# Four chained transformer layers on eight cores: layer 0's cross mask added by TensorE, the sums of the chosen weights on ScalarE, a new order of work

## The chip, the cores and the metric

The kernel runs on the 8 cores of one Trainium2 chip, in one launch. Core b takes batch element b with all weights; the cores do not talk to each other. The metric is the device time in microseconds (us) of the slowest core.

## The reference, cut to what matters

Four layers follow each other on x (8, 256, 256), with a conditioning vector and 77 context tokens for each batch element. There are 16 heads of 16 channels in layers 0 to 2. Everything is float32.

```python
# layer 0: adaLN, self-attention with rotary q and k and a 256 x 256 mask, cross-attention with a mask, GELU MLP
s = jnp.einsum('bqhd,bkhd->bhqk', q, k) * scale
s = jnp.where(mask, s, jnp.finfo(s.dtype).min)
a = jax.nn.softmax(s, axis=-1)
cross = _attn(qc, kc, vc, cond_kv_mask[:, None, None, :]).reshape(b, s, d) @ co_W
# layer 1: adaLN, self-attention in windows of 128, cross-attention over the 16 best context tokens, SwiGLU MLP
scores = jnp.einsum('bqhd,bkhd->bhqk', q, k) / jnp.sqrt(jnp.float32(D))
top_s, top_i = jax.lax.top_k(scores, TOPK)          # TOPK = 16 of 77
attn = jax.nn.softmax(top_s, axis=-1)
# layer 2: adaLN, self-attention over 256, cross-attention, GELU MLP
# layer 3: attention over the 77 context tokens, three experts mixed by a router, gate, residual
```

In these inputs every entry of the cross mask of layer 0 is true.

## The kernel before, in words

The 256 tokens of a core are two halves of 128 rows (j = 0 and 1). Both halves go through the same steps. One list, SEQ, holds all steps of all layers, as (layer, name, number, half); it is merged from nine streams (half 0, half 1, the transposes of each half, the value sums of each half, what both halves share, the keep-warm steps, and the top-16 steps of each half) by a string of digits, MERGE. Every engine walks through SEQ in this order and does its own part of each step, so MERGE alone sets the order on every in-order engine. An engine waits with semaphores for what it reads. Below a step is written as layer.name.number.half: 1.sc.5.0 is group 5 of half 0's scores in layer 1.

The steps that matter here:

- st and norm: VectorE's statistics of a half (L1047 to L1051), GpSimd's power for the reciprocal deviation (L535), VectorE's normalised tokens (L1084). T0, T1, T2: TensorE turns them (L661), ScalarE writes them scaled and shifted to hT (L890).
- KP, QP, V, QC, O, M, MO: the projections (TensorE L583 and L718). In layer 0, KM and QR are the rotary steps of keys and queries: VectorE shuffles (L1148), GpSimd multiplies by the sines (L563), VectorE adds (L1152), and ScalarE writes one half of the masked keys.
- su: TensorE's scores of two groups (self L827 and L824, cross L820). A cross group has 4 heads x 77 keys; there are 4 cross groups for each half. In layers 0 and 2 all of the self scores of half 0 need the keys of both halves.
- sc: for one group, VectorE's maximum (function maxima, L1231 with a mask, L1235 without) and ScalarE's exponentials with their sums (L980). In layer 0 the maximum is four or two fused add-and-max instructions (one for each head, with an accumulator read each) and a negation (L1233).
- In layer 1's cross groups sc is top_eight on VectorE (L1249, L1252, L1253): 8 largest of each head, and the rest without them. mr is next_eight on VectorE (L1263, L1266): the next 8. ck is GpSimd's choice: it marks what was taken (L556) and multiplies the exponentials by the marks (L558). cs is sum_chosen: VectorE's sums of the chosen exponentials (L1278).
- tn: TensorE turns a group's probabilities (L845) and an engine copies them (ScalarE L891, VectorE L1296). sv: the products with the values (L870). sp, DS, ho: the reciprocal of the sums, spread and turned, and the division (L1205, L695, L1214). res: gate and residual (L1098, L1104).
- MK: ScalarE makes both additive masks from bytes; it waits for their loads. 0.st.3 and CN: VectorE's normalisation of the context, which waits for the context's load.
- W: a keep-warm step, two 128x128 products of the identity whose result nobody reads (L788, four rows of the profile each). There are 48.

All weights are loaded by SyncE's queue in a fixed order. Three banks take the projections and transposes in turn, four the scores.

## Time and profile before

| | |
|---|---|
| median of 3 runs | 299.96 us (299.29, 299.96, 301.79) |
| the profiled execution | 301.63 us |
| its span on the slowest core (core 6) | 299.8 us |
| spans of the other cores | 294.4 to 298.4 us |
| busy on core 6 | TensorE 269.0, weight loads 219.6, VectorE 183.2, ScalarE 154.1, GpSimd 49.6 us |

The span is from the first to the last instruction of a core; the execution's own time is 1.83 us longer. A busy TensorE is not TensorE at its peak: keep-warm steps count as busy, and so does work at the lower clock.

### The profile page before, as it was taken

To read this page: it belongs to the slowest core of one execution; us is meant where nothing else is said; L and a number is where in the kernel's file an instruction comes from. 1 tells how busy PE (TensorE), PEld (TensorE's weight loads), DVE (VectorE), ACT (ScalarE), POOL (GpSimd) and SP (SyncE) were. 2 spreads that over 40 slices of the span, in tenths; PEclk is the share of its full clock that TensorE was granted. 3 is DMA by queue.
4 is the path that set the end of the run, shared out by engine and by line. 5 is a ranking of instruction groups with operands and counts; after the bars stand their busy time and mean duration, and the time that the engine had idled before them with its cause. 6 is when DMAs were issued, how large, how long until landed. Compare 5 with 4: busy or idle time off the path is not lost. (4 is left out here: it accounts for less than half of the span.)

```text
span 299.8 us, 6364 instructions; the slowest of 8 cores (294.4 to 299.8 us)
## 1 busy us (share of the span) xinstructions
PE 269.0 (90%) x2356; PEld 219.6 (73%) x2356; DVE 183.2 (61%) x713; ACT 154.1 (51%) x574; POOL 49.6 (17%) x82
## 2 busy tenths in 40 slices
PE   3879999976699899867979999899999998999994
PEld 3766667765599776746969989666676587899993
DVE  1276698788723568699986535677758734332414
ACT  1525487358254399415437222499756462564520
POOL 4130100000122101153437012100100112000000
PEclk9996999999979999968599999999999999999999
DMA  6999962007994490000000000995000000000001
GB/s 159 303 313 340 349 222 77 3 1 205 302 338 211 140 414 9 2 1 2 2 0 3 0 2 0 321 382 228 0 2 3 0 2 0 3 0 2 0 0 35
DMA packets 5110, 32.83 MB, mean 109 GB/s; under 512 B 1403, under 2 KB 3032, under 8 KB 3800
## 3 DMA queue, kind: packets, MB, share of 16 engines
q1 hardware_dynamic: 4792, 31.90, 31.4%
q10 hardware_dynamic: 288, 0.53, 0.5%
q8 instruction: 18, 0.29, 0.4%
q14 instruction: 12, 0.10, 0.1%
HBM read 32.16 MB, written 0.27 MB: 108 GB/s over the span
## 5 line engine op out<-in xcount | busy, mean ns | idle before, releaser
L980 ACT ACTIVATE probs<-bank,nmax 128x77 f32<-128x77 f32 (+2 forms) x192 | 68.8, 395 | 32.0 <-DVE nmax L1233 11.7
L845 PEld LDWEIGHTS bank<-ident,probs 128*128 128x128 f32 (+1 forms) x256 | 29.8, 149 | 17.0 <-ACT probs L980 7.5
L845 PE MATMUL bank<-ident,probs 128*128 128x128 f32 (+1 forms) x256 | 38.7, 288 | 3.7 <-ACT probs L980 1.9
L583 PE MATMUL bank<-hT,w_odd 128*128 128x128 f32 x288 | 38.5, 277 | 1.0 <-ACT hT L890 1.0
L535 POOL TENSOR_TENSOR rstd<-ve,mhalf 128x1 f32<-128x1 f32 (+1 forms) x21 | 11.6, 551 | 158.0 <-DVE ve L1051 157.8
L583 PEld LDWEIGHTS bank<-hT,w_odd 128*128 128x128 f32 x288 | 35.2, 192 | 2.3 <-ACT hT L890 2.2
L980 ACT ACTIVATION_READ_ACCUMULATOR probs<-bank,nmax 128x1 f32 x160 | 35.4, 221 | 0.0
L788 PE MATMUL bank<-ident 128*128 128x128 f32 x192 | 33.9, 321 | 0.0
L788 PEld LDWEIGHTS bank<-ident 128*128 128x128 f32 x192 | 29.9, 230 | 3.5 <-issue 2.0
L583 PE MATMUL bank<-hT,w_even 128*128 128x128 f32 x224 | 30.0, 287 | 1.5 <-ACT hT L890 1.3
L583 PEld LDWEIGHTS bank<-hT,w_even 128*128 128x128 f32 x224 | 28.0, 201 | 3.9 <-ACT hT L890 2.2
L1296 DVE COPY probsT<-bank 128x512 f32<-128x512 f32 (+1 forms) x36 | 24.2, 683 | 4.8 <-PE bank L845 4.4
L890 ACT ACTIVATE hT<-bank,mods 128x128 f32<-128x128 f32 x32 | 12.9, 458 | 27.5 <-PE bank L661 27.5
L891 ACT ACTIVATE probsT<-bank 128x512 f32<-128x512 f32 (+1 forms) x28 | 16.9, 612 | 13.8 <-PE bank L845 10.7
L1235 DVE TENSOR_REDUCE nmax<-bank 128x2 f32<-128x512 f32 (+2 forms) x32 | 19.1, 631 | 5.3 <-PE bank L827 3.7
L827 PE MATMUL bank<-KM,kq 32*128 32x512 f32 x64 | 18.3, 680 | 2.0 <-DVE kq L1152 1.4
L1098 DVE TENSOR_TENSOR upd<-bank,gates 128x256 f32<-128x256 f32 x16 | 6.8, 423 | 17.7 <-PE bank L718 12.9
L718 PE MATMUL bank<-w_even,hid 128*128 128x256 f32 x64 | 14.5, 380 | 0.0
L1231 DVE CUSTOM_DVE_ANT_0 bank<-bank,maskS 128x256 f32<-128x256 f32 x32 | 12.9, 446 | 2.5 <-PE bank L827 2.5
L949 ACT ACTIVATE hid<-bank,vec 128x128 f32<-128x128 f32 x32 | 9.1, 368 | 9.9 <-PE bank L583 9.8
L1084 DVE TENSOR_SCALAR xh<-X,mv,rstd 128x256 f32<-128x256 f32 x20 | 9.9, 494 | 6.2 <-POOL rstd L535 6.0
L661 PE MATMUL bank<-ident,xh 128*128 128x128 f32 x40 | 8.8, 303 | 5.3 <-DVE xh L1084 5.3
(186 smaller groups left out, 460.6 us busy)
## 6 DMA issues: line engine op xcount, KB each, us to landing
w_odd<-in_w3a SPq DMA_DIRECT2D x1, 6144.0 KB, 21.9
w_even<-in_w SPq DMA_DIRECT2D x1, 4096.0 KB, 15.2
w_odd<-in_w SPq DMA_DIRECT2D x1, 3072.0 KB, 24.0
w_odd<-in_ada SPq DMA_DIRECT2D x1, 2304.0 KB, 21.3
w_more<-in_w3b SPq DMA_DIRECT2D x1, 2057.0 KB, 28.2
w_even<-in_w SPq DMA_DIRECT2D x1, 2048.0 KB, 30.5
w_odd<-in_w SPq DMA_DIRECT2D x1, 2048.0 KB, 14.1
w_more<-in_ada SPq DMA_DIRECT2D x1, 1792.0 KB, 13.3
```

The lines of the kernel that those rows point to most:

```text
L535: nc.gpsimd.tensor_tensor(rstd[0:rows, k:k + 1], ve[0:rows, k:k + 1], mhalf[0:rows, :], ALU.pow).then_inc(rstd_ready, 1)
L583: last = nc.tensor.matmul(dst, x, y, start=(n == 0), stop=(n == len(pairs) - 1))
L718: last = nc.tensor.matmul(b_[:, 0:D], hid[:, j, k, :], w["m2"][:, k, 0:D], start=(k == 0), stop=(k == HT_N - 1))
L788: nc.tensor.matmul(b_[:, 0:P], ident[:, :], ident[:, :], start=True, stop=True)
L827: last = nc.tensor.matmul(dst, kq[rows, j, CT + c, :], KM[rows, c, :, :], start=True, stop=True)
L845: last = nc.tensor.transpose(b_[0:keys, at:at + P], probs[:, score_slot(scores), src:src + keys], ident[:, :])
L890: ident_ = lambda o, x, **kw: nc.scalar.activation(o, x, ACT.Identity, **kw)
L891: copy_ = lambda o, x, **kw: nc.scalar.activation(o, x, ACT.Copy, **kw)
L980: last = nc.scalar.activation(probs[:, r, x * width:(x + 1) * width], score_bank(t)[:, x * width:(x + 1) * width], ACT.Exp, bias=nmax[:, r ...
L1231: link(nc.vector.tensor_tensor_reduce(sc[:, x, :], sc[:, x, :], m, 1.0, NEG, ALU.add, ALU.max, top1[:, r, x:x + 1]))
L1235: nc.vector.tensor_reduce(nmax[:, r, 0:hg], sc, AX_X, ALU.max, negate=True).then_inc(maxed, 1)
L1296: nc.vector.tensor_copy(probsT[0:keys_, turn_slot(t), 0:w], bank_of(t)[0:keys_, 0:w]).then_inc(emptied["V"], 1)
```

## The change

1. Layer 0's cross scores get their mask from TensorE. Behind each score product a second product is added into the same bank: a stationary row of ones (1x128, in the same rows of the array) by the mask's row, repeated for two heads (1x154). VectorE's part of such a group becomes the one maximum without a mask that layer 2 uses (L1235's kind, 128x308), in place of four fused instructions and a negation. A hidden key is now at -2^127 instead of the lowest float. GpSimd sets the ones at the start.
2. sum_chosen moves from VectorE to ScalarE: one tensor_reduce of 128x308 becomes four copies of 128x77 with an accumulator.
3. ck waits for the mr of its own group by the count of mr steps, not of ck steps; two assertions or waits on such counts are added.
4. MERGE is another string with the same 490 steps.

```diff
-                            last = nc.tensor.matmul(dst, kq[rows, j, CT + c, :], KMc[rows, c, :, :], start=True, stop=True)
+                            last = nc.tensor.matmul(dst, kq[rows, j, CT + c, :], KMc[rows, c, :, :], start=True, stop=l > 0)
+                            if l == 0:
+                                one = slice(32 * r, 32 * r + 1)
+                                last = nc.tensor.matmul(dst, ones[one, :], maskC[one, :].unsqueeze(1).to_broadcast([1, 2, SC]), start=False, stop=True)
...
+                    if l == 0:
+                        pe.wait_ge(masks_ready, 2)
+                        pe.wait_ge(tokens_padded, 4)
...
+            def sum_chosen(t):
+                l, _, n, j = t
+                act.wait_ge(chosen, CHECKED[l, "ck", n, j])
+                wait_nth(act, choice_summed, CHOICE_SUMMED[t] - 1)
+                p = probs[:, score_slot((l, "sc", n, j)), 0:CROSS_HEADS * SC].rearrange("p (h k) -> p h k", h=CROSS_HEADS)
+                for x, (c, quad, u) in enumerate(group_heads(l, n)[1]):
+                    hh = c * HPT + 2 * quad + u
+                    last = copy_(unread[:, x, :], p[:, x, :], accum_out=sums[:, j, hh:hh + 1])
+                last.then_inc(choice_summed, 1)
...
-                if l == 0:
+                if l == 0 and not cross:
...
-                        m = maskC[:, :] if cross else maskS[:, j, :]
-                        link(nc.vector.tensor_tensor_reduce(sc[:, x, :], sc[:, x, :], m, 1.0, NEG, ALU.add, ALU.max, top1[:, r, x:x + 1]))
+                        link(nc.vector.tensor_tensor_reduce(sc[:, x, :], sc[:, x, :], maskS[:, j, :], 1.0, NEG, ALU.add, ALU.max, top1[:, r, x:x + 1]))
...
-            def sum_chosen(t):
...
-                nc.vector.tensor_reduce(of_quad, p.rearrange("p (c u) k -> p c u k", c=CT), AX_X, ALU.add).then_inc(choice_summed, 1)
```

The order of the steps where the two strings differ most (- before, + after, decoded from MERGE):

```
start
- 0.T0.0.0 norm.0.1 W W KP.0.0 MK W st.3 T0.0.1 KM.0.0 W KP.0.1 CN W KM.0.1 QP.0.0 QR.0.0 W V.0.0 W QP.0.1 su.0.0
+ norm.0.1 W W T0.0.0 T0.0.1 KP.0.0 KP.0.1 W W KM.0.0 MK QP.0.0 KM.0.1 st.3 QR.0.0 V.0.0 W W QP.0.1 W CN W su.0.0
layer 0, cross
- T1.0.0 sv.7.1 ho.0.1 QC.0.0 O.0.1 res.0.1 su.4.0 sc.8.0 st.1.1 sc.9.0 su.5.0 GR norm.1.1 tn.8.0 W T1.0.1 W sc.10.0 tn.9.0
  W QC.0.1 sc.11.0 su.4.1 sc.8.1 sc.9.1 su.5.1 sp.1.0 sc.10.1 W tn.10.0 tn.11.0 sc.11.1 DS.1.0 tn.8.1 W tn.9.1 sv.11.0 ho.1.0
+ T1.0.0 ho.0.1 AT O.0.1 res.0.1 QC.0.0 su.4.0 st.1.1 sc.8.0 sc.9.0 GR su.5.0 norm.1.1 W T1.0.1 sc.10.0 tn.8.0 tn.9.0 QC.0.1
  su.4.1 sc.11.0 sc.8.1 sc.9.1 W sp.1.0 su.5.1 tn.10.0 tn.11.0 DS.1.0 sc.10.1 W tn.8.1 tn.9.1 sv.11.0 sc.11.1 ho.1.0
layer 1, self
- sc.2.0 V.0.1 tn.0.0 sc.3.0 su.0.1 tn.1.0 sp.0.0 tn.2.0 KC sc.0.1 tn.3.0 DS.0.0 sc.1.1 su.1.1 sv.3.0 ho.0.0 sc.2.1 O.0.0
+ sc.2.0 V.0.1 sc.3.0 W tn.0.0 tn.1.0 tn.2.0 sp.0.0 su.0.1 DS.0.0 sc.0.1 tn.3.0 sc.1.1 su.1.1 sv.3.0 ho.0.0 KC O.0.0 W sc.2.1
layer 1, cross (top 16)
- sc.4.0 mr.4.0 W sv.3.1 sc.5.0 ck.4.0 ho.0.1 W O.0.1 cs.4.0 mr.5.0 ck.5.0 su.3.0 res.0.1 tn.4.0 W st.1.1 tn.5.0 sc.6.0
  norm.1.1 cs.5.0 W T1.0.1 W mr.6.0 sc.7.0 W QC.0.1 W su.2.1 ck.6.0 cs.6.0 mr.7.0 ck.7.0 tn.6.0 sc.4.1 mr.4.1 W sc.5.1 cs.7.0
  su.3.1 W ck.4.1 W W tn.7.0 W sp.1.0 W DS.1.0 cs.4.1 sv.7.0 mr.5.1 ho.1.0 sc.6.1 O.1.0 ck.5.1 res.1.0 tn.4.1 cs.5.1 st.2.0
  mr.6.1 tn.5.1 W W W ck.6.1 W norm.2.0 T2.0.0 sc.7.1 cs.6.1 W mr.7.1 ck.7.1 W 2.KC tn.6.1 M.0.0 M.1.0 cs.7.1 tn.7.1 sp.1.1
+ sc.4.0 sc.5.0 mr.4.0 ck.4.0 W W W W cs.4.0 su.3.0 sv.3.1 ho.0.1 O.0.1 tn.4.0 mr.5.0 ck.5.0 cs.5.0 res.0.1 st.1.1 W sc.6.0
  W norm.1.1 W W T1.0.1 mr.6.0 W ck.6.0 QC.0.1 W su.2.1 sc.7.0 cs.6.0 W tn.5.0 mr.7.0 ck.7.0 tn.6.0 W sc.4.1 cs.7.0 tn.7.0 W
  mr.4.1 ck.4.1 sc.5.1 W sv.7.0 sp.1.0 DS.1.0 su.3.1 cs.4.1 mr.5.1 ho.1.0 W sc.6.1 O.1.0 ck.5.1 W 2.KC cs.5.1 res.1.0 st.2.0
  W W mr.6.1 tn.4.1 tn.5.1 ck.6.1 W norm.2.0 T2.0.0 cs.6.1 W sc.7.1 mr.7.1 M.0.0 ck.7.1 M.1.0 tn.6.1 cs.7.1 sp.1.1 tn.7.1
```

Behind layer 1's cross stage the two lists differ by steps that change places with a neighbour or two; the last ten steps are the same but for 3.RR.0.0.

## Rows read from the trace of the kernel before

**Rows 1.** The page's slices of core 6's span, busy tenths in 40 slices of 7.5 us.
```profile
PE   3879999976699899867979999899999998999994
DVE  1276698788723568699986535677758734332414
```

**Rows 2.** Busy time of each engine (instructions) in stretches of core 6, with granted clock and DMA.
```profile
60.00:70.00 10.00, 7.29 (x77) 5.58 (x76) 7.80 (x52) 6.67 (x36) 0.55 (x1) 1.00 0.07 18
140.00:150.00 10.00, 8.66 (x53) 7.87 (x52) 9.36 (x60) 4.49 (x16) 3.95 (x5) 0.69 0.01 2
170.00:180.00 10.00, 9.97 (x70) 8.81 (x69) 5.03 (x15) 2.07 (x7) 1.29 (x2) 1.00 0.01 2
```

**Rows 3.** Span and mean granted clock of two cores.
```profile
core 0: 295.8 us, clock 0.969
...
core 6: 299.8 us, clock 0.960
```

**Rows 4.** Timeline of core 6 at the start: start us, us, engine, line, operation.
```profile
13.27 0.72 ACT L890 ACTIVATE maskS<-hid,floor 128x512 f32<-128x512 uint8 x1 [1.84 <-DMA maskCb<-in_mask_C]
...
15.10 0.42 DVE L1047 BATCH_NORM_STATS2 stats<-upd 77x6 f32<-77x256 f32 x1 [4.71 <-DMA upd<-in_ctx]
...
15.88 0.45 DVE L1148 STREAM_SHUFFLE hid<-bank 128x256 f32<-128x256 f32 x1
...
22.40 1.13 PE L827 MATMUL bank<-KM,kq 32*128 32x512 f32 x4 [1.45 <-DVE kq L1152]
```

**Rows 5.** The same two steps (first shuffle, first scores) in core 0's timeline.
```profile
13.40 0.45 DVE L1148 STREAM_SHUFFLE hid<-bank 128x256 f32<-128x256 f32 x1
...
20.15 1.13 PE L827 MATMUL bank<-KM,kq 32*128 32x512 f32 x4
```

**Rows 6.** Timeline of core 6 in layer 0's cross stage.
```profile
60.89 0.83 PE L820 MATMUL bank<-KMc,kq 32*128 32x154 f32 x16
...
61.80 0.24 DVE L1231 CUSTOM_DVE_ANT_0 bank<-bank,maskC 128x77 f32<-128x77 f32 x1
...
62.79 0.42 DVE L1047 BATCH_NORM_STATS2 stats<-X 128x6 f32<-128x256 f32 x1
...
62.92 0.33 ACT L980 ACTIVATE probs<-bank,nmax 128x77 f32<-128x77 f32 x1 [2.41 <-DVE nmax L1233]
...
63.23 0.32 ACT L980 ACTIVATE probs<-bank,nmax 128x77 f32<-128x77 f32 x1
...
82.31 0.69 PE L661 MATMUL bank<-ident,xh 128*128 128x128 f32 x2 [1.12 <-DVE xh L1084]
```

**Rows 7.** Groups of VectorE by line and shape: count, busy us, mean ns, idle before.
```profile
L1278 DVE TENSOR_REDUCE sums<-probs 128x4 f32<-128x308 f32 x8 | 3.7, 466 | 0.0
...
L1235 DVE TENSOR_REDUCE nmax<-bank 128x4 f32<-128x308 f32 x8 | 3.4, 471 | 0.4 <-PE bank L820 0.3
```

**Rows 8.** Timeline of core 6 from layer 1's self stage to the MLP.
```profile
121.27 0.81 ACT L890 ACTIVATE hT<-bank,mods 128x128 f32<-128x128 f32 x2 [0.48 <-PE bank L661]
...
124.86 0.68 DVE L1249 MAX8 top<-bank 128x8 f32<-128x77 f32 x4 [2.46 <-PE bank L820]
...
126.55 0.66 DVE L1263 MAX8 top<-left 128x8 f32<-128x77 f32 x4
...
128.26 0.99 POOL L556 TENSOR_SCALAR left<-left 128x308 f32<-128x308 f32 x1 [6.65 <-DVE left L1266]
...
130.57 2.08 PE L583 MATMUL bank<-w_odd,oT 128*128 128x256 f32 x4 [2.86 <-DVE oT L1214]
...
142.78 0.68 DVE L1249 MAX8 top<-bank 128x8 f32<-128x77 f32 x4 [0.42 <-PE bank L820]
...
151.89 0.42 DVE L1214 TENSOR_TENSOR oT<-bank,rden 128x256 f32<-128x256 f32 x1 [0.88 <-PE bank L870]
...
157.77 0.44 PE L661 MATMUL bank<-ident,xh 128*128 128x128 f32 x2 [1.38 <-DVE xh L1084]
...
158.94 1.01 PE L583 MATMUL bank<-ctxnT,w_even 128*128 128x77 f32 x8
```

More of the change, by code:

```diff
@@ L36 @@
 NEG = -3.4028234663852886e38
+HIDDEN = -2.0 ** 127
 TAKEN = -3.0e38
@@ L195 @@
 MERGE = (
-    "667170076017706761071671007071007700200711022601066116620202306113210641172311130416301300305603105101100100612717027101"
-    "111017221037340130031050011101101010001010110100101011000120120261201140103170030367013070170875081718880127120187178071"
-    "718888219718179772707094901090390937779700197997630093105110101111061110101011770107101100000107017020022111220024012031"
-    "112331041303101100533161003050170100110612210610620211111164030033603066105101010111110000101001110000010011001011011110"
-    "1101111101"
+    "760607176177010177060160077176706070021007660011022261126066702102134031103121113641033013035005101611001006017102211011"
+    "701220173341073010731005101011101011000010110010101001100107222010121140607110006301330301700887777805112888117071771878"
+    "171087288271827991740019907109769007793397009719090391305110111011061111010707117010170110000071002000121122100220401322"
+    "111304310301103101350160330151000010116127106201221111061410630033316050116010100111006010100101000110001001101001011111"
+    "1110111101"
 )
@@ L237 @@
 CHOSEN = {t: k + 1 for k, t in enumerate(t for t in SCORES if is_top_k(t[0], t[2]))}
-CHECKED, CHOICE_SUMMED = order("ck"), order("cs")
+FOUND, CHECKED, CHOICE_SUMMED = order("mr"), order("ck"), order("cs")
 EARLIER_CHOICE = {t: x[2:] for t in CHOSEN for x in CHOSEN if CHOSEN[x] == CHOSEN[t] - 2}
@@ L312, in build @@
         sums = sb("sums", [P, HALVES, H])
+        unread = sb("unread", [P, CROSS_HEADS, SC])
         rsum = sb("rsum", [P, HALVES, H])
@@ L321, in build @@
         floor_ = sb("floor", [P, 1])
+        ones = sb("ones", [P, P])
         warm = sb("warm", [P, 2])
@@ L521, in _ @@
             nc.gpsimd.memset(mhalf[:, :], -0.5).then_inc(s_zero, 1)
-            nc.gpsimd.memset(floor_[:, :], NEG).then_inc(s_zero, 1)
+            nc.gpsimd.memset(floor_[:, :], HIDDEN).then_inc(s_zero, 1)
             nc.gpsimd.memset(gate_rows[:, :, :].rearrange("p k d -> p (k d)"), 0.0).then_inc(s_zero, 1)
@@ L530, in _ @@
             pool.wait_ge(tokens_padded, 3)
+            nc.gpsimd.memset(ones[:, :], 1.0).then_inc(tokens_padded, 1)
+            pool.wait_ge(tokens_padded, 4)
             def root(nth, rows, k):
@@ L553, in _ @@
                     p = probs[:, score_slot(scores_), 0:CROSS_HEADS * SC]
-                    pool.wait_ge(taken, CHECKED[t])
+                    pool.wait_ge(taken, FOUND[l, "mr", n, j])
                     pool.wait_ge(exped, SCORED[scores_])
@@ L974, in exponentiate @@
                     if is_top_k(l_, n_):
+                        assert SEQ_AT[l_, "cs", n_, j_] < SEQ_AT[t]
                         act.wait_ge(choice_summed, CHOICE_SUMMED[l_, "cs", n_, j_])
@@ L1000, in _ @@
                         copy_turned(t)
+                elif name == "cs":
+                    sum_chosen(t)
                 elif name == "MK":
@@ L1005, in _ @@
                     for m, mb in ((maskS[:, :, :].rearrange("p j k -> p (j k)"), maskSw.bitcast(U8)), (maskC[:, :], maskCb[:, :])):
-                        ident_(m, mb, bias=floor_[:, :], scale=-NEG).then_inc(masks_ready, 1)
+                        ident_(m, mb, bias=floor_[:, :], scale=-HIDDEN).then_inc(masks_ready, 1)
                 elif name == "BK":
@@ L1261, in next_eight @@
                 settle()
+                wait_nth(dve, taken, FOUND[t] - 1)
                 for x in range(CROSS_HEADS):
```

7 lines of the change are left out of this document (removed).

## The prediction

> **What bounds the kernel now.** I read the slices first, to see where TensorE is not full, then the busy times of single stretches, then the spans of the cores, then the timeline at the places where TensorE waits. The slices show a kernel with two regimes [rows 1]. In most of the span TensorE is at 9 tenths. In three places it is at 6 to 8: the start, the slices from about 60 to 83 us (layer 0's cross stage), and those from about 123 to 158 us (layer 1's cross stage with its top 16). In the second and third, VectorE is the fuller engine: 7.80 of 10 us against 7.29 at 60 us, and 9.36 of 10 at 140 us, where part of TensorE's 8.66 is keep-warm work and the clock is at 0.69 on average, a mix of its two levels [rows 2]. Against that, 170 to 180 us shows the saturated regime: TensorE 9.97, VectorE 5.03 [rows 2].
>
> What follows from this is the rule that I use throughout. At 157.77 us half 0's normalised tokens reach TensorE, which had been without useful work, and from there it has both halves' MLP and the rest of the kernel in front of it [rows 8]. Time taken out ahead of that point moves the whole rest forward; time taken off VectorE behind it is worth nothing. The same holds for 82.31 us, where half 0 reaches layer 0's MLP after a wait of TensorE for VectorE [rows 6].
>
> The spans differ: 295.8 us on core 0, 299.8 on core 6 [rows 3]; the next slowest has 298.4. The slowest core sets the time, so its start matters. On core 6 ScalarE stands at the mask's load until 13.27 us and VectorE at the context's load until 15.10, both ahead of work of the main path; the first shuffle of the keys starts at 15.88 and the first scores at 22.40 [rows 4]. On core 0 these are 13.40 and 20.15 [rows 5].
>
> **The start.** The new order puts MK and st.3 behind the first rotary step. On core 6 the keys of half 0 can be shuffled from about 14.0 us, an estimate between core 0's 13.40 [rows 5] and 15.88 [rows 4]: the projection stands right behind the eviction as on core 0, but TensorE is still at the low clock there. From shuffle to scores core 6 took 22.40 - 15.88 = 6.5 us and core 0 20.15 - 13.40 = 6.75. In the new list st.3 falls into this stretch (about 0.8 us) and CN (0.4) leaves it: 14.0 + 6.6 + 0.4 = 21.0. That is **1.4 us** earlier. The bounds are nothing (a core like 0, whose shuffle was at 13.40 already) and 3 us (core 6 comes to core 0's 20.15, and the clock does not fall behind its wait of 1.45 us for the queries, which costs core 6 more in the next 5 us). GpSimd's memset of the ones lies in its idle time ahead of its first power, at nothing; with that cover gone it is 0.2 to 0.3 us, once.
>
> **Layer 0's cross stage.** Before, a group costs VectorE 62.79 - 61.80 = 0.99 us from its first fused instruction to the next step [rows 6]. After, it is one maximum of 0.471 us [rows 7], which the queue overlaps a little: 0.42. So 0.57 us for each of 8 groups, 4.6 us in all. TensorE gets 4 more products in each unit of two groups. A unit of eight rows took half of 0.83 us [rows 6], so the four mask products, with the same 154 columns, are another 0.42, 1.7 us for the four units. A product of one row has no row in this trace. Its bounds are 0.03 us for each of 32 instruction rows (1 us in all) and double the row shown (3.3 us). I take the row's, as the columns are equal and only the depth differs. It stands in a stage in which TensorE is idle for 2.7 of 10 us, and 0.42 of it ahead of the first maximum.
>
> I followed the new list with these durations, counted from the first cross scores s = 60.89: scores done s + 0.85, first exponential s + 1.4 (before: 62.92, which is s + 2.0). ScalarE needs 63.23 - 62.92 = 0.31 us for a head [rows 6], 1.24 for a group, 9.9 for eight, and is the next to be late. It finishes half 0's last group at s + 7.7, sp.1.0 follows at s + 8.6, DS and its eviction at s + 10.8, sv.11.0 at s + 12.8, O.1.0 at s + 14.5, the residual at s + 15.5. Statistics, power and normalisation end at s + 17.9, so T2.0.0 comes at s + 18.0. It came at 82.31, s + 21.4. That is **3.4 us**. The bounds are 1.1 us (four groups of half 0 at 0.57, half of it hidden) and 4.6 (all that leaves VectorE).
>
> The row of scores shows 16 products in 0.83 us, 52 ns each, with pairs in the same rows of the array [rows 6]. The Trainium skill ("TensorE: Matmul & The Clock Gate", the section on packing small matmuls) says that a weight load overlaps with a running product only if it goes to another row group; the mask product sits in the row group of its score product. By that rule the loads would be bare and the stage's gain would shrink by some 3 us, the double bound above; the trace's pairs speak against it, as they share a row group too. The same skill's page "ScalarE: Activation LUTs" (rules for kernel authors) wants additions on VectorE; that is taken up as the slower rival below.
>
> **Layer 1's self stage.** The new order has DS.0.0 ahead of half 1's exponentials on ScalarE and moves KC and a copy behind half 0's path. ScalarE is the full engine there: it reaches T1.0.0's eviction at 121.27 us with only 0.48 us of waiting [rows 8]. One copy less ahead of it (0.6 us) and a wait less give **1.2 us**; bounds 0 and 2.
>
> **The top-16 stage.** On VectorE a group takes 126.55 - 124.86 = 1.69 us (sc) and then 1.54 (mr, up to shortly before GpSimd's start at 128.26) [rows 8]. Each cs costs VectorE 0.466 us, of which the next step overlaps 0.08 [rows 7]: 0.39. Six of the eight stand ahead of norm.2.0: 2.3 us. The other part is waits. VectorE waited 0.42 us for half 1's scores at 142.78 [rows 8] and 0.88 for sv.7.0 at 151.89 [rows 8]. Both go, as O.0.1 does not sit behind an idle TensorE (2.86 us before 130.57, and then four products in 2.08 us at the low clock [rows 8]), and sv.7.0 is now ahead of DS.1.0. Some 0.7 us more is what I find too little in these terms: VectorE's short steps that stretch where GpSimd works beside them. Followed step by step with VectorE full, norm.2.0 ends at 153.4 on the old clock of events, T2.0.0 at 153.5 against 157.77: **4.3 us**. The bounds are 2.3 and 5.2.
>
> ScalarE gets eight cs. A head is bounded by the exponential with its accumulator, 0.31 us, below by 0.2; I take 0.30, so 1.2 for a cs and 9.7 for eight. ScalarE is busy for 4.49 of 10 us there [rows 2], so it holds. But each cs waits for GpSimd's ck, about 1.9 us behind mr (an estimate: two steps, of which the first takes 0.99 [rows 8]), and what is queued behind it on ScalarE waits too. For cs.4.0 that is tn.4.0's copy, for cs.5.0 the exponentials of sc.6.0, for cs.6.1 those of sc.7.1. In the first cases VectorE's next sc ends later than the cs (by 0.1 us for cs.5.0). In the last case, cs.6.1 and sc.7.1 end at 157.2 on the same clock, then the table for silu, and TensorE must wait for M.0.0's bank before tn.7.1: **1.0 us lost**, bounds 0 and 2. 2.KC (1.01 us at 158.94 [rows 8]) moves ahead of T2.0.0, into time filled with keep-warm steps: **0.9 us**.
>
> **The rest.** Behind this TensorE is full. Neighbours change places, which I set at nothing, with 1.5 us either way. The last four weights' load, issued at the end of layer 1's MLP, keeps its distance to its reader, as both move together.
>
> **How the numbers follow.** 1.4 + 3.4 + 1.2 + 4.3 + 0.9 - 1.0 = 10.2 us. Against the profiled execution (301.63, span 299.8 on core 6) that is 291.4; it was 1.7 us above the median of the runs, from which the sum would be 289.8. For a core like 0 the first term is nothing and the span would be about 287, so core 6 is no longer far behind. I take **291.0**, near the upper of the two, as every wait taken out may leave a shorter one.
>
> **Rivals.** (a) Only what is taken off VectorE counts, and the new order gives nothing of its own: 4.6 us times about three quarters in layer 0, 2.3 in layer 1, so 301.6 - 3.5 - 2.3 = **296**. For it: TensorE's idle time in layer 1's stage is largely filled, and the old order was as closely packed. Against it: the loads ahead of the main path at the start and the 2.86 us wait are plainly matters of order. Chance 0.18. (b) The waits only move, to ScalarE: both stages end at their old times, **299.5**. For it: ScalarE has 6.67 of 10 us in layer 0's stage already [rows 2]. Chance 0.08. (c) Slower: ScalarE's order becomes the bound of the top-16 stage. It then holds, for each group, the exponentials (1.24 at most), a cs (1.2) and GpSimd's 1.9 us bare: 4.3 us against VectorE's 3.2. Eight times 1.1 is 8.8 us lost instead of 4.3 won: 301.6 - 1.4 - 3.4 + 8.8 = **306**. It decides from where the wait in front of each cs is more than about 0.6 us with an exponential queued behind it. The list speaks against it: two to four VectorE steps stand between each mr and what is queued behind its cs. Chance 0.07. (d) The mask products run as said but on a clock that falls, or their loads are bare: 3 us less, **294**; inside my range. (e) All bounds at their good end, and all cores alike: **286**, chance 0.06. The forecast with (d) keeps 0.61.
>
> About 1% is what a measurement of this kernel can tell from no change. The range goes from 286.5 to 297.5, which takes in (a) and leaves out (b), (c) and part of (e). Faster by over 1% (under 297): the forecast, (e) and nearly all of (a), 0.83. Within 1%: 0.09. Slower: 0.08.
>
> **What would show it.** Right: core 6 starts its first scores near 21 us; VectorE under 6 of 10 us in layer 0's cross stage and ScalarE its fullest; T2.0.0 of layer 0 and of layer 1 about 5 and 10 us earlier than 82.31 and 157.77; spans of the cores within 3 us. Wrong: exponentials in the top-16 stage that wait for a cs; a TensorE that waits behind T2.0.0 for silu's bank for more than 2 us; mask products of over 0.1 us for an instruction row; or a stage behind 175 us with new waits of TensorE.

## The result, and the profile after

The changed kernel takes **309.43 us** (median of 5 runs, 308.11 to 311.34) against 299.35 us of the kernel before (5 runs beside it, 298.43 to 301.79): 1.032 times its time, 95% interval 1.027 to 1.037. It is slower by 3.2%. (The medians of the experiments below are over all runs of a kernel, and their ratios over those runs alone in which no die was disturbed, so that a median over 300 can stand beside a ratio under 1.) The forecast was 291.0 us, faster, with a range of 286.5 to 297.5: wrong in sign, and 18 us off.

The spans say that every core lost, from 5.7 us (core 6, 299.8 before) to 12.8 us (core 5, 294.8 before), so this is no matter of one slow core as on core 6 before [rows 3]. Core 6 itself is now an ordinary one:

```profile
core 0: 304.9 us, clock 0.952
...
core 3: 302.2 us, clock 0.964
...
core 5: 307.6 us, clock 0.959
core 6: 305.5 us, clock 0.958
```

The page's slices (core 5, 40 slices of 7.7 us; PEclk is TensorE's granted clock in tenths of full speed), to be held against [rows 1]:

```profile
PE   5699999899979988795788999989998999998994
...
DVE  0366879544462366779988343676868753332514
...
PEclk9999999987598999999969999999999999999999
```

The ninth to eleventh digit, 61 to 85 us, show the clock at 8, 7 and 5 tenths. VectorE is at 4 tenths in all three, where it had 8, 8 and 7 in [rows 1]. The windows of core 6 (busy time of PE, PEld, VectorE, ScalarE and GpSimd, then the clock) answer to [rows 2]:

```profile
60.00:70.00 10.00, 9.53 (x70) 8.28 (x69) 4.31 (x12) 4.96 (x27) 0.55 (x1) 0.75 0.21 38
70.00:80.00 10.00, 9.53 (x57) 8.64 (x56) 3.63 (x9) 4.57 (x27) 0.00 (x0) 0.67 1.04 295
...
140.00:150.00 10.00, 6.90 (x57) 5.98 (x56) 9.76 (x71) 7.07 (x33) 5.72 (x7) 1.00 0.01 2
...
170.00:180.00 10.00, 10.00 (x92) 8.83 (x91) 4.49 (x15) 3.08 (x15) 1.09 (x2) 1.00 0.01 2
```

From 60 to 70 us VectorE went from 7.80 to 4.31 of 10 us [rows 2], as it was meant to. TensorE went from 7.29 to 9.53, and its clock from 1.00 to 0.75. The stage has changed its bound: it now hangs on TensorE. In layer 1's cross stage VectorE is still full (9.76 at 140 us), there at a clock of 1.00 where it was 0.69, and at 170 us the saturated regime is as it was.

The timeline of core 6 in layer 0's cross stage shows what fills TensorE. L829 are the score products, L832 the mask products, L613 is what comes next on the engine:

```profile
60.94 0.52 PE L829 MATMUL bank<-KMc,kq 32*128 32x154 f32 x2 [0.47 <-ACT kq L903]
61.31 0.42 PE L832 MATMUL bank<-maskC,ones 1*128 1x154 f32 x2
61.57 0.53 PE L829 MATMUL bank<-KMc,kq 32*128 32x154 f32 x4
61.84 0.53 PE L832 MATMUL bank<-maskC,ones 1*128 1x154 f32 x4
62.21 0.42 PE L829 MATMUL bank<-KMc,kq 32*128 32x154 f32 x2
62.47 0.42 PE L832 MATMUL bank<-maskC,ones 1*128 1x154 f32 x2
62.82 1.07 PE L613 MATMUL bank<-w_odd,crep 128*32 128x256 f32 x16
```

A unit of two groups holds the engine from 60.94 to 62.82, 1.88 us for 16 instruction rows, eight of them mask. The counts show how they run: two and two rows of the first group alone, then four and four, in which both groups are under way, then two and two of the second group alone. Before, 16 rows without mask, which were two units, held it for 0.76 us, from the row at 60.89 in [rows 6] to the next instruction:

```profile
61.65 1.07 PE L607 MATMUL bank<-w_odd,crep 128*32 128x256 f32 x16
```

VectorE, the engine that was relieved, then stands and waits for TensorE, and the stage's exit comes 28.1 us after its scores where it came after 21.4:

```profile
66.40 0.48 DVE L1260 TENSOR_REDUCE nmax<-bank 128x4 f32<-128x308 f32 x1 [1.70 <-PE bank L832]
...
73.82 0.86 DVE L1260 TENSOR_REDUCE nmax<-bank 128x4 f32<-128x308 f32 x2 [3.06 <-PE bank L832]
...
78.28 0.69 DVE L1313 COPY probsT<-bank 77x512 f32<-77x512 f32 x1 [3.11 <-PE bank L857]
```
```profile
89.05 0.69 PE L667 MATMUL bank<-ident,xh 128*128 128x128 f32 x2 [1.12 <-DVE xh L1110]
```

The last row answers to 82.31 in [rows 6]. The transposes (L857) ahead of the 3.11 us of waiting run at the half clock: 1.99 us for eight at 77.11, where the same eight take 1.04 at the full one.

**Where the time went.** The same marks were read in the timelines of all eight cores of each profiled execution; the table has their medians in us. "Cross" is the first exponential of layer 0's cross stage, "MLP 0" and "MLP 1" the normalised tokens of half 0 for the two MLPs, "layer 1" layer 1's first normalisation, "top 16" the first exponential of its cross stage.

| kernel | first exp | cross | MLP 0 | layer 1 | top 16 | MLP 1 | end |
|---|---|---|---|---|---|---|---|
| before | 23.4 | 59.6 | 79.0 | 91.9 | 122.8 | 153.4 | 295.7 |
| changed | 23.2 | 62.4 | 89.0 | 102.4 | 133.4 | 162.6 | 304.8 |
| mask on VectorE (e1) | 23.2 | 61.9 | 80.3 | 93.0 | 123.9 | 152.9 | 295.0 |
| mask alone (e2) | 23.6 | 59.6 | 79.8 | 92.4 | 123.3 | 154.3 | 296.7 |
| order alone (e3) | 23.1 | 61.8 | 80.2 | 92.6 | 123.6 | 158.2 | 301.4 |
| sums alone (e4) | 23.1 | 58.9 | 78.3 | 91.3 | 122.2 | 154.7 | 297.7 |
| mask products 32 deep (e7) | 23.5 | 62.7 | 84.0 | 96.8 | 127.8 | 156.2 | 298.3 |
| mask, new cross order (e8) | 23.4 | 60.1 | 83.1 | 95.5 | 126.4 | 156.9 | 299.2 |
| alternating products (e5n) | 23.5 | 62.1 | 80.5 | 92.7 | 123.7 | 152.7 | 294.8 |
| old head (h1) | 22.9 | 58.9 | 80.1 | 92.6 | 123.6 | 152.3 | 294.5 |
| gates later (f5) | 23.8 | 61.2 | 79.6 | 92.4 | 123.4 | 151.7 | 294.0 |
| old layer 0 (h3) | 23.9 | 60.4 | 79.7 | 92.1 | 123.1 | 151.1 | 293.3 |
| mended (h5) | 23.0 | 59.1 | 78.1 | 90.3 | 121.3 | 149.2 | 291.7 |
| before, alternating mask (f7) | 23.4 | 59.3 | 77.8 | 90.0 | 120.9 | 151.7 | 293.9 |

Between "cross" and "MLP 0" the changed kernel lost 7.2 us, in layer 0's self stage before it 3.0. From "layer 1" to "MLP 1" it won 1.3, and from there on nothing moved.

### The profile page after: what moved, and what is told of

Read it like the earlier page. It is cut to its first block, busy times and chain, and to the rows that moved or that the text cites. A ratio compares the mean times of both kernels' runs of the same rounds, so it can differ in the third digit from the quotient of the medians.

```text
span 307.6 us, 6428 instructions; the slowest of 8 cores (302.2 to 307.6 us)
## 1 busy us (share of the span) xinstructions
PE 276.7 (90%) x2388; PEld 227.3 (74%) x2388; DVE 178.1 (58%) x641; ACT 162.4 (53%) x638; POOL 49.5 (16%) x83
## 4 chain that ended last, share of the span: by engine, by line
PE 35%; DVE 7%; ACT 4%; issue 2%; POOL 2%; DVEq 0%; ACTq 0%; POOLq 0%
PE bank L589 20%; PE bank L724 3%; PE bank L857 3%; PE bank L839 2%; PE bank L745 2%; PE bank L882 2%; ACT probs L993 1%; PE bank L667 1%; DVE nmax L1260 1%; POOL rstd L541 1%; DVE xh L1110 1%; DVE left L1292 1%; PE bank L829 0%; PE bank L701 0%; DVE KM L1191 0%
## 5 line engine op out<-in xcount | busy, mean ns | idle before, releaser
L857 PEld LDWEIGHTS bank<-ident,probs 128*128 128x128 f32 (+1 forms) x256 | 30.7, 153 | 15.0 <-issue 4.9
L857 PE MATMUL bank<-ident,probs 128*128 128x128 f32 (+1 forms) x256 | 38.5, 291 | 3.7 <-ACT probs L993 1.6
L589 PEld LDWEIGHTS bank<-hT,w_even 128*128 128x128 f32 x224 | 29.2, 208 | 1.3 <-issue 0.5
L1260 DVE TENSOR_REDUCE nmax<-bank 128x4 f32<-128x308 f32 (+2 forms) x40 | 22.8, 598 | 10.0 <-PE bank L832 5.1
L839 PE MATMUL bank<-KM,kq 32*128 32x512 f32 x64 | 17.0, 639 | 1.4 <-ACT probs L993 0.8
```

The lines of the kernel that those rows point to most:

```text
L589: last = nc.tensor.matmul(dst, x, y, start=(n == 0), stop=(n == len(pairs) - 1))
L839: last = nc.tensor.matmul(dst, kq[rows, j, CT + c, :], KM[rows, c, :, :], start=True, stop=True)
L857: last = nc.tensor.transpose(b_[0:keys, at:at + P], probs[:, score_slot(scores), src:src + keys], ident[:, :])
L1260: nc.vector.tensor_reduce(nmax[:, r, 0:hg], sc, AX_X, ALU.max, negate=True).then_inc(maxed, 1)
```

## The experiments

Ratios are to the kernel before, from runs beside it on the same chip, with their 95% intervals.

### Parts of the change alone

**e1, the mask on VectorE again**, new order and sums on ScalarE kept:

```diff
-                if l == 0 and not cross:
+                if l == 0:
...
-                            if l == 0:
-                                one = slice(32 * r, 32 * r + 1)
-                                last = nc.tensor.matmul(dst, ones[one, :], maskC[one, :]...
```

> The changed kernel with one part undone: layer 0's cross mask is added by VectorE's fused instruction again; the new order and the chosen sums on ScalarE stay. Theory T1 (the mask products make the loss: in the changed kernel a unit of two groups takes TensorE 1.95 us alone where before two units together took 0.83, and the clock falls behind it): about 9 us come back, so 300 to 302 us, and layer 0's MLP starts near 81 to 83 us. Rival T2 (the new order makes the loss, the mask products are only where it shows): 307 to 309 us. Rival T3 (both share it): 303 to 306.

Measured 299.61 us, ratio 1.002 (0.999 to 1.006), about as T1 had it. Nearly all of the loss is gone with the mask products.

**e2, the mask on TensorE alone**, in the kernel before:

```diff
+                            if l == 0:
+                                one = slice(32 * r, 32 * r + 1)
+                                last = nc.tensor.matmul(dst, ones[one, :], maskC[one, :]...
...
-                if l == 0:
+                if l == 0 and not cross:
```

> The kernel before with one part of the change alone: the mask of layer 0's cross scores added by TensorE; the old order, chosen sums on VectorE. T1 (mask products): 305 to 308 us, with the loss inside layer 0's cross stage. T2 (order): 298 to 300, as VectorE's half of a microsecond for each group is won and the products are hidden. T3 (both): 302 to 304.

Measured 301.21, ratio 1.006 (1.002 to 1.011). Neither theory's number: the same mask products cost 1.8 us in the old order and 9.8 in the new one with its sums on ScalarE (309.4 against e1's 299.6). The parts work against each other.

**e3, the new order alone:**

```diff
-MERGE = old
+MERGE = new
```

> The kernel before with only the new order. T1 (mask products): 299 to 302 us; about 2.5 us later at the end of layer 0's self stage, some of it won back in layer 1. T2 (order): 306 us or more, with the loss in layer 0's cross stage, as half 0's exponentials there are queued differently. T3: 302 to 304.

Measured 306.83, ratio 1.026 (1.017 to 1.035). It is as slow as the rival wanted, but not where the rival wanted it. Layer 0 ends 0.7 us late (1.1 in e1); most of the loss lies in layer 1's cross stage, 4.0 us between "top 16" and "MLP 1", and 0.9 come in behind it. The timeline of core 5 has the reason for the 4.0: a sum of chosen values, left on VectorE, now comes right behind GpSimd's check (ck), and VectorE waits for it:

```profile
128.71 0.47 DVE L1286 TENSOR_REDUCE sums<-probs 128x4 f32<-128x308 f32 x1 [2.03 <-POOL probs L564]
```

Of such waits there are three from 120 to 165 us, 5.4 us in sum:

```profile
DVE sums L1286 <- POOL probs L564: 5.4, 3, 2.0
```

So the new order needs the sums on ScalarE.

**e4, the sums on ScalarE alone**, in the old order:

```diff
+                elif name == "cs":
+                    sum_chosen(t)        # ScalarE's list
...
-                elif name == "cs":
-                    sum_chosen(t)        # VectorE's list
```

> The kernel before with only the chosen sums moved to ScalarE, in the old order. T1 and T2 agree: 298 to 300 us, as eight sums of 0.39 us leave VectorE in layer 1's cross stage and ScalarE takes 1.2 us for each. A rival (T4: a sum on ScalarE that waits for GpSimd's check holds up the exponentials behind it): 302 us or more, with ScalarE idle ahead of sums in the old order, where a sum stands right behind its check.

Measured 302.56, ratio 1.012 (1.003 to 1.020). Slower, as T4 said, but T4's mechanism is not what the trace of core 5 shows: no sum on ScalarE has a wait for GpSimd there. At "top 16" this run is 0.6 us ahead of the kernel before, and at "MLP 1" 1.3 us behind. Why is left open. What it tells is that the order and the sums belong together: alone 2.6% and 1.2% slower, together (e1) 0.2%.

### What makes the mask products dear

**e8, the mask alone, with the new order in layer 0's cross stage only** (steps 110 to 155 of 490):

```diff
-MERGE = old
+MERGE = old[:110] + new[110:155] + old[155:]
```

> As the run with the mask alone on TensorE (old order, sums on VectorE, 301.2 us), with steps 110 to 155, layer 0's cross stage, in the new order. Alone, the mask products cost 1.8 us, the order and the sums together 0.2; all three together 10. Theory A (mask products and the new order of the cross stage work against each other: half 0's groups stand closer together there, so every product is on the path and the clock falls): 306 to 309 us. Rival B (it is the later start, and the cross stage's order is harmless): 300 to 302 us.

Measured 304.15, ratio 1.015 (1.010 to 1.020): between the two, and so is the clock from 56 to 92 us, 0.88 as the mean of the cores (e2 0.92, the changed kernel 0.77). From "cross" to "MLP 0" it takes 23.0 us, e2 20.2 and the kernel before 19.4; the new order of this stage costs 2.8 us there if mask products are in it. Without them it won 1.0 (e3: 18.4). The changed kernel takes 26.6, so another 3.6 us are not in e8. One step that e8 does not have can be read in the lists. Half 0's two units stand ahead of step 110, so in e8 they still stand together as in the old order; in the changed kernel the projection of the gates (L613 in the timeline above, from 62.82 to 63.82) stands between them. What that step costs by itself, and what the later start costs, was not measured.

**e5n, the products of a unit's two groups alternate**, nothing else:

```diff
-                for g in groups:
-                    ...
-                        for c in range(CT):
+                for c in range(CT):
+                    for masked_ in (False, True):
+                        for g in groups:
```

> The changed kernel, with the products of a unit's two groups alternating, so that each weight load goes to other rows of the array than the product that runs: the same products, the same number, the same sums. If bare loads are the price (a unit of two groups took 1.9 to 2.1 us in the changed kernel, 0.80 without mask products), a unit falls to 1.2 us or less and the kernel comes to 302 to 305 us. Rival: the price is a fixed one for each product of one row, or for an accumulation onto a bank just written: the unit stays at 1.9 us and the time at 308 to 310.

Measured 302.15, ratio 1.009 (1.006 to 1.013): 7.3 us back. The unit, again core 6:

```profile
61.46 0.53 PE L833 MATMUL bank<-KMc,kq 32*128 32x154 f32 x4 [0.47 <-ACT kq L916]
61.82 0.43 PE L831 MATMUL bank<-maskC,ones 1*128 1x154 f32 x4
62.09 0.43 PE L833 MATMUL bank<-KMc,kq 32*128 32x154 f32 x4
62.35 0.43 PE L831 MATMUL bank<-maskC,ones 1*128 1x154 f32 x4
62.71 1.07 PE L613 MATMUL bank<-w_odd,crep 128*32 128x256 f32 x16
```

It takes 62.71 - 61.46 = 1.25 us where it took 1.88. The same 16 instruction rows, the same columns and sums; only the neighbours of each in the queue have changed. The counts are now four in every line: both groups are under way from the first row to the last. The pace inside a group did not change. From line to line, which is two rows of each group, it is 0.26 or 0.27 us here, and 61.84 - 61.57 = 0.27 in the changed kernel. In the trace's single rows, at the full clock and on every core, two that follow each other in the same 32 rows of the array start 130 to 136 ns apart (206 or 235 from the first to the second), in the kernel before, which has no mask products, in the changed kernel and here. So neither a mask product nor its load is dear in itself. A group with its mask is eight such rows deep in place of four, and in the changed kernel the second group starts only behind the fifth row of the first. On products of different row groups the run agrees with the Trainium skill ("TensorE: Matmul & The Clock Gate", the section on packing small matmuls): they run side by side.

The time of the kernel hangs on one core here. Seven cores end at 294.2 to 296.1 us, core 5 at 299.9, with a clock of 0.86 from 56 to 92 us.

**e6n, one mask product of 308 columns for each group in place of two**, put first, groups alternating:

```diff
-                                dst = score_bank(g)[:, 2 * c * SC:2 * (c + 1) * SC]...
-                                last = nc.tensor.matmul(dst, ..., to_broadcast([1, 2, SC]), start=False, stop=True)
+                                dst = score_bank(g)[:, 0:CROSS_HEADS * SC]...
+                                last = nc.tensor.matmul(dst, ..., to_broadcast([1, CROSS_HEADS, SC]), start=True, stop=False)
```

> The changed kernel with one mask product of 308 columns for each group in place of two of 154, first in its bank, and the groups alternating as in the interleaved run: 12 instruction rows of products in place of 16 for each pair of groups in four-row pieces. Equal columns, three quarters of the loads. If loads are the price: equal to the interleaved run or up to 1 us faster, 301 to 305 us. If columns are the price: equal to the interleaved run. If neither order nor count matters: 308 to 310.

Measured 301.15, ratio 1.004 (1.001 to 1.008). The unit takes 1.25 us on core 3, as in e5n:

```profile
61.70 0.79 PE L830 MATMUL bank<-maskC,ones 1*128 1x308 f32 x4 [0.47 <-ACT kq L917]
62.33 0.69 PE L834 MATMUL bank<-KMc,kq 32*128 32x154 f32 x8
62.95 1.07 PE L613 MATMUL bank<-w_odd,crep 128*32 128x256 f32 x16
```

With a quarter fewer loads and equal columns it is no shorter, so the columns set the pace and not the loads. The single rows say the same: behind the group's first row, the next one starts 258 to 260 ns after a row of 308 columns, and 130 to 136 after one of 154. Pace and columns double together, which leaves no time for a load that runs by itself, though load and product are in the same 32 rows of the array. The same section of the Trainium skill says that a load overlaps with a running product only if it goes to another row group; the trace shows otherwise here, and the measurement decides.

**e7, mask products of 32 rows in place of one**, in the changed kernel's own arrangement:

```diff
-HIDDEN = -2.0 ** 127
+HIDDEN = -2.0 ** 122
-                                one = slice(32 * r, 32 * r + 1)
+                                one = slice(32 * r, 32 * r + 32)
```

> The changed kernel with mask products of 32 rows in place of one (all 32 rows hold the mask, which is 1/32 as large), the same number, columns and order. If a product of one row is the trouble (too little work in the array, so that the clock falls: 0.72 to 0.81 from 56 to 92 us in the changed kernel): 302 to 305 us. If bare loads are, the depth makes no difference: 308 to 310.

Measured 303.34, ratio 1.013 (1.009 to 1.018). This is the surprise of the study: **6.1 us back by depth alone**. The cross mask hides nothing in these inputs, so the products add zeros at either depth. The unit is as long as in the changed kernel (61.94 - 60.06 = 1.88 us on core 6), so no load and no product became cheaper:

```profile
60.06 0.52 PE L829 MATMUL bank<-KMc,kq 32*128 32x154 f32 x2 [0.47 <-ACT kq L903]
...
61.59 0.42 PE L832 MATMUL bank<-maskC,ones 32*128 32x154 f32 x2
61.94 1.07 PE L613 MATMUL bank<-w_odd,crep 128*32 128x256 f32 x16
```

What changed is the clock. The windows from 56 to 92 us on core 6 (the number after GpSimd's is the granted clock), in three fences: the changed kernel, e7, e5n.

```profile
56.00:92.00 36.00, 32.88 (x275) 28.58 (x276) 17.53 (x48) 15.86 (x76) 3.06 (x5) 0.77 0.67 195
```
```profile
56.00:92.00 36.00, 32.85 (x294) 28.51 (x287) 18.22 (x49) 18.86 (x86) 4.21 (x7) 0.95 0.65 208
```
```profile
56.00:92.00 36.00, 32.21 (x337) 27.48 (x338) 20.66 (x57) 18.84 (x86) 4.33 (x7) 1.00 0.64 198
```

Over the eight cores the changed kernel has 0.72 to 0.81 there (mean 0.77), e7 0.86 to 1.00 (0.94), e5n 0.86 to 1.00 (0.98), e1 0.95 to 1.00 (0.98), e2 0.86 to 1.00 (0.92), the kernel before 0.91 to 1.00 (0.95). From 0.77 to 0.94 over 36 us is 6.1 us of full clock, an estimate, and as much as e7 won. By the marks 5.0 us are there at "MLP 0", 5.6 at "layer 1" and 6.4 at "MLP 1". The two levels are 1.2 and 2.4 GHz; the changed kernel spends some 17 of the 36 us at the lower one. Ahead of the fall on core 6, at about 65 us, TensorE had no idle time since 60.94: it was busy with score products, mask products of one row, and the gates' 16 products between the two units. On all eight cores the clock fell during half 0's two units or between them; in e7, with the same products 32 rows deep, on none.

**e9, more keep-warm work**: four products in place of two in each of the four keep-warm steps of this stage.

```diff
-                for _ in range(2):
+                for _ in range(4 if t[0] == 0 and 14 <= t[2] <= 17 else 2):
```

> The changed kernel with four products in place of two in each of the four keep-warm steps of layer 0's cross stage (14 to 17). It adds 2 us of work for TensorE at the full clock. If a falling clock makes up half of the loss and denser work holds it: 304 to 307 us, with a clock over 0.9 from 56 to 92 us. If the clock falls all the same, or is no part of the loss: 310 to 312.

Measured 310.96, ratio 1.037 (1.031 to 1.042). The mean clock from 56 to 92 us stays at 0.77 (seven cores at 0.72 to 0.76), and the time is that of the changed kernel (1.032, 1.027 to 1.037) within the intervals. More filler of this kind does not hold the clock.

### Which of the order's steps lose in layer 0's self stage

**h1, the first 110 steps in the old order**, the rest new, sums on ScalarE, mask on VectorE:

```diff
-MERGE = new
+MERGE = old[:110] + new[110:]
```

> The first 110 steps in the old order (up to the queries and first scores of layer 0's cross stage), the rest in the new one; chosen sums on ScalarE, layer 0's cross mask on VectorE. The run with the mask on VectorE was 2.3 us behind the kernel before at the first cross exponential and 0.7 us ahead of it at the end. If the gates' chain (adaLN steps ahead of the sixth group's scores, ScalarE idle for 2.8 us there) is what the new order loses in layer 0's self stage, all of the 2.3 us come back: 296.5 to 298 us, ratio 0.990 to 0.995. Rival: what is behind had its waits filled by the delay, and only 0 to 1 us come back: 299 us.

Measured 300.73, ratio 1.001 (0.998 to 1.005). All of e1's delay at "cross" came back (58.9, where e1 has 61.9 and the kernel before 59.6), and was lost again in the next 20 us, "MLP 0" being at 80.1; at the end 0.5 us of it was left, the rival's number. Four of the eight cores have a clock of 0.86 from 56 to 92 us. On core 3 it is an idle TensorE that comes ahead of the fall, in the seam between the two orders:

```profile
61.68 0.44 PE L667 MATMUL bank<-ident,xh 128*128 128x128 f32 x2 [1.96 <-DVE xh L1104]
```

**f5, e1 with two steps of the gates' chain moved back** behind the scores of groups 7 and 3, where the old order has them:

```diff
-su.3.0 AT.1.0 GR.0.0 W.13.0 sc.6.0 tn.5.0 su.1.1 sc.7.0 ... sc.3.1 su.2.1
+su.3.0 W.13.0 sc.6.0 tn.5.0 su.1.1 sc.7.0 AT.1.0 ... sc.3.1 GR.0.0 su.2.1
```

> The run with the mask on VectorE (new order, sums on ScalarE), with two steps of the gates' chain (the turn of the adaLN row and the row of gates) moved back behind the scores of groups 7 and 3, as in the old order. If this chain ahead of the sixth group's scores is what layer 0's self stage lost in the new order (2.3 us at the first cross scores): 2 us of it come back at that mark, and 297.5 to 299 us at the end. Rival: it is the place of the context's keys and values or of the turned copies, and 0 to 0.5 us come back.

Measured 303.77, ratio 0.992 (0.987 to 0.998). At the first exponential of half 0's last self group 1.4 of the 2.2 us came back (39.2, against 40.6 in e1 and 38.4 before), at "cross" 0.7 of 2.3. ScalarE's longest wait from 30 to 50 us on core 5 fell from 2.8 to 0.9 us; e1's line, then f5's:

```profile
ACT probs L987 <- DVE nmax L1253: 5.3, 5, 2.8
```
```profile
ACT probs L987 <- DVE nmax L1253: 4.0, 7, 0.9
```

So this chain is one cause of the self stage's loss, and not all of it. This run has the new order but for these two steps, and its interval lies under 1.

### Versions with the old order in layer 0, and with alternating products

**h3, all of layer 0 (155 steps) in the old order**, the rest new, sums on ScalarE, mask on VectorE:

```diff
-MERGE = new
+MERGE = old[:155] + new[155:]
```

> All of layer 0 (155 steps) in the old order, the rest in the new one; chosen sums on ScalarE, layer 0's cross mask on VectorE. By the marks of the two runs, layer 0 ends with the kernel before (its MLP's last residual near 91.9 us) and what follows takes 202.0 us as in the run with the mask on VectorE, where the kernel before takes 203.8: 297.5 us, ratio 0.994. If the slowest of eight cores takes the difference back, as in the run with the old head: 299 to 300.

Measured 299.54, ratio 0.997 (0.993 to 1.001). The marks do as forecast (293.3 at the end, 2.4 less than before), but the slowest of eight cores takes most of it back (the spans run from 290.8 to 296.3), and the interval does not show a gain.

**h5, h3 with the mask on TensorE and alternating products**, that is, e5n with h3's order:

```diff
-MERGE = new
+MERGE = old[:155] + new[155:]
...
-                for g in groups:
+                for c in range(CT):
+                    for masked_ in (False, True):
+                        for g in groups:
```

> As the run with all of layer 0 in the old order, and the mask of layer 0's cross scores on TensorE with the products of a unit's two groups alternating. TensorE pays about 0.5 us for each unit, VectorE is 0.5 us shorter for each group. If TensorE's idle time in this stage hides the products, T2 of layer 0 comes up to 1.5 us earlier: 296 to 297.5 us. If the clock falls as it did in the run with the mask alone (0.86 to 1.00 from 56 to 92 us): 299 to 300.

Measured 298.34, ratio **0.987** (0.980 to 0.994). In the old order the two units of half 0 stand together, and their 32 rows take 59.34 - 57.45 = 1.89 us on core 6. With the changed kernel's arrangement the same 32 take 58.67 - 55.51 = 3.16 us in e2:

```profile
57.45 0.53 PE L833 MATMUL bank<-KMc,kq 32*128 32x154 f32 x4
...
58.08 0.54 PE L833 MATMUL bank<-KMc,kq 32*128 32x154 f32 x8
...
59.34 0.85 PE L613 MATMUL bank<-w_odd,crep 128*32 128x256 f32 x12
```
```profile
55.51 0.52 PE L829 MATMUL bank<-KMc,kq 32*128 32x154 f32 x2
...
58.67 1.07 PE L613 MATMUL bank<-w_odd,crep 128*32 128x256 f32 x16
```

**f1, h5 with mask products of 32 rows:**

```diff
-HIDDEN = -2.0 ** 127
+HIDDEN = -2.0 ** 122
-                                rows, one = slice(32 * r, 32 * r + 32), slice(32 * r, 32 * r + 1)
+                                rows, one = slice(32 * r, 32 * r + 32), slice(32 * r, 32 * r + 32)
```

> As the run with layer 0 in the old order and alternating products, with the mask products of 32 rows in place of one. That run was 1.3% faster than the kernel before and its clock stood at 0.91 to 1.00 from 56 to 92 us. If depth still matters once the products alternate: 1 us more, 294 to 295 us on undisturbed runs, all cores at 0.95 or more. If alternating had already taken away what lets the clock fall: the same time, ratio 0.985 to 0.990.

Measured 296.79, ratio 0.987 (0.983 to 0.992). The same as h5: once the groups alternate, depth makes no difference that these runs can show. It confirms h5's gain with a narrower interval.

**f7, the kernel before with alternating mask products, and nothing else:**

```diff
-                for g in groups:
+                for c in range(CT):
+                    for masked_ in (False, True):
+                        for g in groups:
```

> The kernel before with the mask of layer 0's cross scores on TensorE, the products of a unit's groups alternating, and nothing else (old order, chosen sums on VectorE). With the changed kernel's arrangement of the products it was 1.8 us slower than before. If bare loads and the clock made that: ratio 0.990 to 0.997, as layer 0's cross stage becomes 1 to 1.5 us shorter. If the gain of the mended run needs the new order behind it: 1.000.

Measured 299.11, ratio 0.996 (0.993 to 1.000): with e2 at 1.006, the cost is gone by the order of products within a unit alone. "MLP 0" comes at 77.8, where e2 has 79.8 and the kernel before 79.0; in the whole time a gain is barely clear of none.

## Why the prediction was wrong

**What bounds the kernel, and the stage's exit as the point to watch: right.** The changed kernel's loss at T2.0.0 of layer 0 was carried to the end nearly whole: 10.0 us at "MLP 0", 9.1 at the end.

**The price of a mask product: the step that failed.** It was "another 0.42" for the four of a unit, 1.7 us for the four units. Against e1's unit of eight rows alone (60.66 - 59.93 = 0.73 us) they cost 1.15 us, 4.6 for the four at the full clock, over the bound of 3.3:

```profile
59.93 0.80 PE L826 MATMUL bank<-KMc,kq 32*128 32x154 f32 x8 [0.47 <-ACT kq L897]
60.66 1.07 PE L613 MATMUL bank<-w_odd,crep 128*32 128x256 f32 x16
```

The reading behind it was "16 products in 0.83 us, 52 ns each, with pairs in the same rows of the array", and "a unit of eight rows took half". Those 16 are two units side by side, in four groups of rows. Core 6's trace of before had a unit alone, eight rows in the same time:

```profile
68.56 0.80 PE L820 MATMUL bank<-KMc,kq 32*128 32x154 f32 x8 [0.51 <-ACT kq L891]
```

So half as many rows did not take half the time. What sets the length of a unit is how deep the fullest group of rows is, at some 131 ns a row (e5n), and whether the groups run side by side. The mask doubles the depth from four to eight, which is 1.25 - 0.73 = 0.52 us, near the 0.42. The other 1.88 - 1.25 = 0.63 us is lost because a unit's two groups no longer run side by side, and that the forecast did not have. Its doubt of bare loads was right (e6n), but the average that it put in their place was not a price of one unit. Nor would the rule on loads have brought the forecast near: as it worked that out, the stage would have gained some 3 us less, still a gain.

**What is late next: failed with it.** In the walk through the list ScalarE was to be the next bound (exponentials, "1.24 for a group, 9.9 for eight"). On core 6 it was TensorE: VectorE waited for the mask products for up to 3.06 us and ScalarE for VectorE. TensorE was counted as "idle for 2.7 of 10 us", with room; but the work was put on the path ahead of each maximum, and from 60 to 70 us it filled all but 0.47 of the 10.

**The clock: named in rival (d), and priced far too low.** "On a clock that falls, or their loads are bare: 3 us less". The clock fell, and that alone is 5 to 6.1 us (changed kernel against e7). The loads were not bare (e6n). e5n's 7.3 us hold the shorter units and the clock that does not fall then, and can't be added to the 6.1. Of the 2.5 us between e5n (302.2) and e1 (299.6) the trace shows only core 5's fallen clock. Why the clock falls with products of one row and not with 32 is open too; the runs show only that it did here.

**Layer 0's self stage: a term that the sum does not have.** "Neighbours change places, which I set at nothing, with 1.5 us either way" was said of the work behind layer 1's cross stage, where it held. For the self stage the forecast had neither a term nor a reason for none, and the new order lost 2.3 us by its end (e1 at "cross"). The gates' chain in front of the sixth group's scores, which was in the list, is 0.7 to 1.4 of it (f5).

**The start, 1.4 us: failed.** The mark moved by 0.2 (table), core 6's first scores from 22.40 [rows 4] to 21.95 us. Mask and context moved as said, and the first shuffle came 1.48 us earlier, but not the scores:

```profile
14.40 0.44 DVE L1174 STREAM_SHUFFLE hid<-bank 128x256 f32<-128x256 f32 x1
...
16.68 0.71 ACT L902 ACTIVATE maskS<-hid,floor 128x512 f32<-128x512 uint8 x1
...
21.95 1.13 PE L839 MATMUL bank<-KM,kq 32*128 32x512 f32 x4
```

From shuffle to scores it is 7.55 us here, and 6.5 before; the forecast had 7.0. On core 0, which was to gain nothing, the scores came at 19.11 where they had come at 20.15 [rows 5]: single cores scatter by as much as this term.

**Layer 1's self stage, 1.2 us: nothing.** From "layer 1" to "top 16" it takes 30.9 us before, 31.0 in the changed kernel and in h3.

**The top-16 stage, 4.3 us: mis-sized.** From "top 16" to "MLP 1" it took 30.6 us before, 29.2 in the changed kernel, 29.0 in e1, 28.0 in h3, 27.9 in h5: 1.4 to 2.7 us. Six sums taken from VectorE are 2.3. Little of the 1.3 for waits came, and nothing is seen of the 0.7 for short steps, much as rival (a) had it. On core 5 VectorE stood idle for 1.8 us from 125 to 150 us before, and for 1.3 in e1. The sums on ScalarE cost 1.0 us (four of 0.25), near the 1.2 assumed, and rival (c) did not come. Their own waits for GpSimd are 3.3 us in e1 (core 5, 120 to 155 us), but VectorE waited for a sum on ScalarE only once, for 0.4 us:

```profile
ACT unread L897 <- POOL probs L564: 3.3, 3, 2.6
...
DVE rsum L1225 <- ACT unread L897: 0.4, 1, 0.4
```

**The rest: right in sum.** From "MLP 1" to the end: 142.3 us before, 142.2 changed, 142.1 in e1. The order's 2.KC (0.9 won) and silu's bank (1.0 lost) cancel as summed; neither was measured by itself.

**The rivals.** None had this outcome. The one on the slower side was placed in the top-16 stage and on ScalarE. A mechanism in TensorE (its clock, or loads that are bare) was named in (d), and was bounded by "inside my range" without asking what falls due behind it.

How much of the forecast's 10.2 us was in the change at all can be read from h5: with the products arranged to run side by side, and layer 0 in its old order, it is worth 1.3%, or 3.9 us.

## What to carry to other kernels

Before small products are added between others, look at which rows of the array the neighbours in the queue use: in this kernel 16 such products took 1.88 us in one order and 1.25 in another, with the same work. Price an added product by how much deeper it makes the fullest group of rows, from a unit that stands alone in the trace, and not by an average over several units that ran side by side. And an order of work that was made for one distribution of costs should be judged with that distribution: here the order, the sums and the mask each lost when they stood alone, the mask lost most in the new order, and the largest gain came when each stood where the others left room for it.

## What the runs showed of the hardware

- With equal busy times of TensorE on core 6, 32.88 and 32.85 of 36 us, the granted clock was 0.77 with mask products of one row and 0.95 with 32 rows, at the same length of a unit. The kernel with 32 rows was 6.1 us faster. Once products of different row groups alternate, the depth made no difference (h5 and f1: 0.987 both).
- More filler did not help (e9: mean clock 0.77, as without it).
- Instruction rows of small products that follow each other in the same 32 rows of the array started 130 to 136 ns apart for 154 columns and 258 to 260 for 308 (e6n; all cores, full clock, behind the first), with or without mask products, one row deep or 32. The average over a unit depends on how many groups of rows run side by side: 118 ns for a row in the changed kernel (1.88 us for 16), 78 alternating between two groups (e5n), 59 with two units together (h5: 32 rows in 1.89 us), 48 with four groups and no mask (0.76 us for 16), and 91 for a unit alone without mask (e1: 0.73 us for 8).
